# A two-layer graph network on one core: the index search of 36 of 50 edge groups moves into the second layer's loop

## The chip, the cores and the metric

The kernel runs on one core of a Trainium2 chip. The metric is the device time of one execution in microseconds. Engines are named as in the profile: PE (TensorE, with PEld for its weight loads), DVE (VectorE), ACT (ScalarE), POOL (GpSimd) and SP (SyncE). POOL issues the indirect DMAs (gathers and scatters of rows), SP all other DMAs.

## What is computed

Two layers of message passing over 50,000 nodes of 128 values and 25,000 edges, which are sorted by destination. Cut to what matters:

```python
h  = relu(layernorm(x))
# layer 0: attention over the edges of each destination
hs, rh = h @ w.T, edge_attr @ w_r.T
e   = leaky_relu(s_src[src] + s_dst[dst] + s_rel)        # one score per edge
a   = exp(e - segment_max(e, dst)[dst]);  a /= segment_sum(a, dst)[dst]
agg = segment_sum(a[:, None] * (hs[src] + rh), dst)
x1  = x + relu(where(deg > 0, agg + hs @ loop_w, hs))
# layer 1: continuous-filter convolution
h1  = relu(layernorm(x1))
W   = ssp(ssp(edge_attr @ w1.T + b1) @ w2.T + b2)        # ssp = softplus - log 2
out = x1 + segment_sum((h1[src] @ fc1_w.T) * W, dst)
```

## The kernel before

**Tiles and groups.** The edges lie in 197 tiles of 127 (row 0 of a tile carries on the sum of the tile before), four tiles to a group, 50 groups (the last has one tile). The nodes are 49 blocks of 1024 rows.

**First half, layer 0.** A loop over steps c = -1, 0, 1, ..., 56 on every engine. In step c PE turns and projects group c (sources, destinations, edge attributes) and a block of nodes; DVE makes the statistics of c+2 and normalizes part of c+1, ACT normalizes the rest of c+1 and empties PE's banks; the softmax of a batch of three groups passes through stages in steps c+1 to c+3 behind its last group, so that steps are of three kinds. Some seven steps behind, `sum_tile` (L784) adds up a group's attended rows, tile after tile: each tile's sum goes to one PSUM bank of the pair `CB`, ACT carries its row 0 on to the next tile (`carry`, L951), and DVE divides (`weights`, `invert`, `take_shares`) and writes x1 rows of the group's destinations (`finish_x1`, L1341). The sums of a group wait until the shares of the group before are taken, since both use the same banks. `store_x1` on SP writes the rows to `x_rows` behind the nodes. After step 49 no new group comes, and the steps 50 to 56 are a tail of sums.

**Nodes.** Four buffers `xn` go round: load (L419), statistics (L1185), normalize, product, `combine` (L1218) into the same buffer, two stores (L501), and then the next load into it, which SP issues when these stores have landed.

**The search.** For the second layer each edge needs the x1 row of its source. It is a row behind the nodes if the source is some edge's destination, else the node's own row. For a group, `mark_ahead` (L1234, twice) compares its source numbers, spread over the partitions (`srcb`, loaded by `load_src`), with the first destination of each tile; `distances` (L716), four products of 512 columns into bank 7 (`XB`), gives the distance of each source from each place of its tile; `mark_side` (L1242) clamps it; `counts` (L732) sums over the places into columns of `CB[0]`. In step c this runs for group c-2. `read_counts` and `find_x1_rows` (L1356 to L1374), ten DVE instructions that each wait for the one before, make indices `gx` of all 197 tiles from the counts, in step 53, with `split_bias` behind them (eight small instructions on the second layer's bias).

**Second half, layer 1.** POOL waits for the last store (`e_out`), for the nodes and for the indices, and then gathers the x1 rows of the groups (`gather_x1`, L607) into a ring of 12, and scatters finished groups (`scatter`, L614), 11 groups behind: gather of g+11 follows scatter of g. In DVE's step d stand, in this order: `add_sums(d-2)` (L1493), the newton steps and `select_again(d)`, `normalize_x1(d+1)` (L1501), `x1_stats(d+2)` (L1450), `second_filter(d)`, `messages(d)` and `first_filter(d+2)`. PE's step d: `second_filter(d)`, `turn_x1(d)`, `sum_again(d-1, 0)`, `first_filter(d+2)`, `sum_again(d-1, 1)`, `project(d)`, `sum_again(d-1, 2)` and `(d-1, 3)`. Two pairs of banks, `CB1`, take the sums of even and odd groups. All engines run their own instructions in order and wait on semaphores; there is no scheduler, the order is as the code has it.

Of the kernel before, what the change touches and what calls it, by code (L numbers as in the profile page):

```python
# [23 lines left out]
INDEX_LAG = 2  # L24
ACT_DST = 2
XS = 3
LEAD = 11
RING = 12
# [16 lines left out]
def gnn_kernel(nc, x, src, dst, ea, w, w_r, att_w, loop_w, fc1_w, w1, b1, w2, b2, out):  # L45
# [29 lines left out]
    summed_at = {s: g for g, s in sum_step.items()}  # L75
    END = max(summed_at) + 2

# [22 lines left out]
    with ctx:  # L100
# [45 lines left out]
        excol = sb("excol", [P, 2 * HT])  # L146
        stats = sb("stats", [P, 2, LT, 6])
# [55 lines left out]
        drow = sa("drow", [P, EG], U16)  # L203
        srcb = sa("srcb", [P, EG], U16)
        ahead = sa("ahead", [P, 2, EG], BF16)
        side = sa("side", [P, EG], BF16)
# [20 lines left out]
        fin_y = sc("fin_y", [P, TILES], I32)  # L227
        fin_k = sc("fin_k", [P, TILES], I32)
        fin_c = sc("fin_c", [P, TILES], I32)
        fin_m = sc("fin_m", [P, TILES], I32)  # L230
        fin_q = sc("fin_q", [P, TILES], I32)
        fin_f = sc("fin_f", [P, TILES])
        fin_a = sc("fin_a", [P, TILES])
# [16 lines left out]
        TB1, FC, FB1, FB2, CB1 = bank[0], bank[1], bank[2], bank[3], bank[4:8]  # L250
        COUNT0 = 2 * DX

        def sums_at(j, rows=slice(0, P), width=DX):
            return CB[j % 2][rows, (j // 2) * DX:(j // 2) * DX + width]

        def sums1_at(g, j, rows=slice(0, P)):
            return CB1[2 * (g % 2) + j % 2][rows, (j // 2) * D:(j // 2 + 1) * D]
# [51 lines left out]
        dr_in = sem("dst_row_loaded")  # L309
# [69 lines left out]
        def _(sp):  # L379
# [94 lines left out]
            def load_rows(g):  # L474
                if g is not None:
                    wait(sp, s_sel, tiles_to(g))
                    sp.dma_start(drow[:, 0:nt(g) * P], tile_row(mirror_dram, g).partition_broadcast(P)).then_inc(dr_in, 16)
# [26 lines left out]
            def store_x1(g):  # L504
                if g is not None:
                    sp.wait_ge(s_xo, g + 1)
                    sp.dma_start(x1_edges[:, tiles_to(g):tiles_to(g + 1), :],
                                 xdst[:, tiles_to(g):tiles_to(g + 1), :]).then_inc(e_out, 16)

            load_fresh(0)  # L510
            for c in range(FIRST, END + 1):
                load_rows(summed_at.get(c + 1))
                store_x1(summed_at.get(c - 1))
# [112 lines left out]
        def _(pe):  # L626
# [157 lines left out]
            def sum_tile(g, j):  # L784

                if g is None or j >= nt(g):
                    return
# [253 lines left out]
        def _(dve):  # L1041
# [366 lines left out]
            for c in range(FIRST, END):  # L1408
                before, after = summed_at.get(c - 1), summed_at.get(c + 1)
                weights(before)  # L1410
                if c == GE + INDEX_LAG + 1:
                    read_counts()
# [136 lines left out]
```

## Time and profile before

| | |
|---|---|
| three runs | 1183.18 us median (1181.19 to 1189.02) |
| the profiled execution | 1179.88 us, span 1178.1 us |
| busy share of the span | PE 69%, PEld 57%, DVE 77%, ACT 67%, POOL 65% |
| DMA | 199.56 MB, mean 169 GB/s |
| indirect DMAs of POOL | four lines of 197 each, 187.4 to 194.6 us busy a line |
| POOL's longest idle time | 88.9 us ahead of the first x1 gather |

The shares are means over two halves with different limits. The page's slices show DVE at nine tenths or more through most of the first half and at six or seven tenths later, POOL at seven tenths through the second half. A POOL at seven tenths issues without a pause: each of its DMAs is followed by 0.3 us that the profile calls issue.

### The profile page before, as it was taken

To read this page: it belongs to the slowest core of one execution; us is meant where nothing else is said; L and a number is where in the kernel's file an instruction comes from. 1 tells how busy PE (TensorE), PEld (TensorE's weight loads), DVE (VectorE), ACT (ScalarE), POOL (GpSimd) and SP (SyncE) were. 2 spreads that over 40 slices of the span, in tenths; PEclk is the share of its full clock that TensorE was granted. 3 is DMA by queue.
4 is the path that set the end of the run, shared out by engine and by line. 5 is a ranking of instruction groups with operands and counts; after the bars stand their busy time and mean duration, and the time that the engine had idled before them with its cause. 6 is when DMAs were issued, how large, how long until landed. Compare 5 with 4: busy or idle time off the path is not lost. (4 is left out here: it accounts for less than half of the span.)

```text
span 1178.1 us, 21451 instructions
## 1 busy us (share of the span) xinstructions
PE 814.9 (69%) x5377; PEld 675.7 (57%) x5377; DVE 910.0 (77%) x3801; ACT 791.1 (67%) x2095; POOL 765.0 (65%) x810
## 2 busy tenths in 40 slices
PE   3688787788878788878875377766666665767620
PEld 2577776777767677767763155545555444555520
DVE  6788999999999999999977498886666665666720
ACT  2899889798888898978961277775555555555520
POOL 6777756566666666656300377777777777777774
PEclk9999989999998999999995599998888888787865
DMA  5588888787878788888751233333332233223210
GB/s 162 191 272 261 270 252 267 249 284 251 276 231 274 236 271 267 252 277 256 263 176 62 81 105 102 100 101 85 88 86 82 79 86 88 85 86 86 67 41 28
DMA packets 138728, 199.56 MB, mean 169 GB/s; under 512 B 23890, under 2 KB 94679, under 8 KB 138608
## 3 DMA queue, kind: packets, MB, share of 16 engines
q1 hardware_dynamic: 113392, 149.31, 39.3%
q0 software_dynamic: 25216, 48.88, 14.6%
q8 instruction: 47, 0.77, 0.3%
q14 instruction: 73, 0.60, 0.2%
HBM read 110.50 MB, written 90.42 MB: 171 GB/s over the span
## 5 line engine op out<-in xcount | busy, mean ns | idle before, releaser
L607 POOL DMA_INDIRECT x1s<-x_rows,gx x197 | 191.1, 970 | 148.6 <-DMA x_rows<-xdst 88.9
L577 POOL DMA_INDIRECT xs<-in_x,gsrc x197 | 187.4, 951 | 132.9 <-ACT snorm L911 80.5
L614 POOL DMA_INDIRECT out_x<-xdst,sidx x197 | 194.6, 988 | 60.0 <-issue 60.0
L583 POOL DMA_INDIRECT xdst<-in_x,gdst x197 | 188.8, 959 | 60.0 <-issue 60.0
L901 ACT ACTIVATE nnorm<-xn,nmr,rstd 128x128 f32<-128x128 f32 x392 | 161.1, 482 | 4.4 <-DVE nmr L1177 4.4
L712 PE MATMUL bank<-src_w,hT 128*128 128x128 f32 x784 | 112.3, 288 | 71.6 <-DVE xn L1218 68.3
L864 PE MATMUL bank<-msg,same 128*128 128x128 f32 x394 | 92.8, 322 | 83.4 <-ACT msg L1022 79.0
L864 PEld LDWEIGHTS bank<-msg,same 128*128 128x128 f32 x394 | 69.6, 219 | 135.0 <-issue 133.2
L712 PEld LDWEIGHTS bank<-src_w,hT 128*128 128x128 f32 x784 | 99.4, 199 | 79.8 <-issue 55.6
L939 ACT ACTIVATE hT<-bank 128x512 f32<-128x512 f32 (+1 forms) x198 | 111.7, 584 | 34.1 <-PE bank L666 29.9
L1450 DVE BATCH_NORM_STATS2 stats<-x1s 128x6 f32<-128x128 f32 x197 | 42.9, 280 | 114.8 <-DMA x1s<-x_rows,gx 114.8
L791 PE MATMUL bank<-mg,sel 128*128 128x129 f32 x394 | 90.0, 313 | 14.4 <-DVE mg L1338 9.4
L891 ACT ACTIVATE ln_v<-var,eps_col 128x4 f32<-128x4 f32 (+2 forms) x101 | 29.8, 295 | 90.0 <-DVE var L1156 90.0
L1185 DVE BATCH_NORM_STATS2 stats<-xn 128x6 f32<-128x128 f32 x392 | 79.7, 273 | 11.6 <-DMA xn<-in_x 11.5
L958 ACT COPY mg<-bank 1x129 f32<-1x129 f32 x196 | 48.5, 248 | 57.9 <-PE bank L791 56.1
L1022 ACT COPY msg<-bank 1x128 f32<-1x128 f32 x196 | 48.3, 246 | 52.8 <-DVE msg L1474 29.0
L911 ACT ACTIVATE snorm<-xs,nmr,rstd 128x128 f32<-128x128 f32 x197 | 81.4, 490 | 2.4 <-DVE nmr L1177 2.4
L854 PE MATMUL bank<-w_t,act 128*128 128x128 f32 x394 | 80.4, 368 | 0.0
L703 PE MATMUL bank<-src_w,hT 128*128 128x129 f32 x394 | 76.9, 277 | 3.1 <-ACT mg L949 3.1
L791 PEld LDWEIGHTS bank<-mg,sel 128*128 128x128 f32 x394 | 65.8, 209 | 19.1 <-issue 15.4
L704 PE MATMUL bank<-rel_w,eaT 128*128 128x129 f32 x394 | 76.4, 276 | 0.0
L844 PE MATMUL bank<-eaT,w_t 128*128 128x512 f32 (+1 forms) x100 | 69.6, 789 | 7.6 <-DMA eaT<-edge_attr_transposed 4.5
(197 smaller groups left out, 2286.7 us busy)
## 6 DMA issues: line engine op xcount, KB each, us to landing
xn<-in_x SPq DMA_DIRECT2D x49, 512.0 KB
x_rows<-xn SPq DMA_DIRECT2D x49, 512.0 KB
out_x<-xn SPq DMA_DIRECT2D x49, 512.0 KB
edge_attr_transposed<-eaT SPq DMA_DIRECT2D x49, 256.0 KB, 5.4
drow<-mirrored_dst SPq DMA_DIRECT2D x98, 128.0 KB, 3.3
x_rows<-xdst SPq DMA_DIRECT2D x49, 256.0 KB
eaT<-edge_attr_transposed SPq DMA_DIRECT2D x49, 256.0 KB
eab<-in_edge_attr SPq DMA_DIRECT2D x48, 256.0 KB
```

What stands on the lines that cost most here:

```text
L577: pool.indirect_dma_start(xs[:, b, t, :], None, x, bass.IndirectOffsetOnAxis(gsrc[:, k:k + 1], 0)).then_inc(got_src[b], 16)
L583: pool.indirect_dma_start(xdst[:, k, :], None, x, bass.IndirectOffsetOnAxis(gdst[:, k:k + 1], 0)).then_inc(got_dst[b], 16)
L607: pool.indirect_dma_start(x1s[:, r, t, :], None, x1_rows, bass.IndirectOffsetOnAxis(gx1[:, k:k + 1], 0)).then_inc(got_x1[r], 16)
L614: pool.indirect_dma_start(out, bass.IndirectOffsetOnAxis(sidx[:, k:k + 1], 0), xdst[:, k, :], None, bounds_check=N - 1, oob_is_err=False). ...
L712: last = pe.matmul(NB[:, t * D:(t + 1) * D], hT[:, 2 + half, t * P:(t + 1) * P], src_w[:, 0:D], start=True, stop=True)
L791: pe.matmul(sums_at(j), sel[:, g % 2, j, :], mg[:, g % MGS, j, :], start=True, stop=True).then_inc(s_sum, 1)
L854: last = pe.matmul(FB2[:, t * D:(t + 1) * D], act1[:, g % 2, t * P:(t + 1) * P], w2_t[:, :], start=False, stop=t == n - 1)
L864: pe.matmul(sums1_at(g, j), same[:, g % 2, j, :], msg[:, g % 3, j, :], start=True, stop=True).then_inc(s_sum1, 1)
L901: act.activation(nnorm[:, t, :], xn[:, g % 4, t, :], ACT.Identity, bias=nmr[:, b, t:t + 1], scale=rstd[:, b, t:t + 1]).then_inc(s_nn, 1)
L911: act.activation(snorm[:, t, :], xs[:, g % XS, t, :], ACT.Identity, bias=nmr[:, b, i:i + 1], scale=rstd[:, b, i:i + 1]).then_inc(s_ns, 1)
L939: act.activation(to, TB[(turned(g, i) - 1) % 2][:, 0:n], ACT.Copy if i == 2 else ACT.Relu).then_inc(s_te, 1)
L1185: v.bn_stats(stats[:, c % 2, t, :], xn[:, g % 4, t, :]).then_inc(s_stat, 1)
```

## The change

- In the first half only groups 0 to 13 are searched: in the steps 2, 6, ..., 38 and 48 to 51. The loop now ends with step 54. The search of the 14 groups' indices stands in step 54, behind the last `finish_x1`; `split_bias` in step 52.
- Groups 14 to 49 are searched in the second half, group 14+d in step d: `mark_ahead` between the newton steps, `mark_side` at the end of DVE's step, `distances(14+d)` and `counts(13+d)` on PE ahead of the fourth sum, `load_src` and `load_parts` in SP's loop. The counts go to bank 6, and six groups' indices are made at a time, at the steps 7, 13, ..., 37.
- `sum_again` keeps one pair of banks, so the sums of a group wait for `add_sums` of the group before, no longer of the one before that.
- The lead of the gathers is 8 groups and not 11, the ring has 9 places. A gather waits for the indices of its batch.
- The last sums: groups 45 and 46 in step 51, 47 in step 52, 48 and 49 in step 53. 45, 47 and 49 use the banks `TB`, the others `CB`, and a sum waits only for the shares of the group before the last. `drow` has two buffers.

```diff
-INDEX_LAG = 2
+INDEXED = 14
+INDEX_BATCH = 6
-LEAD = 11
-RING = 12
+LEAD = 8
+RING = 9
...
-    summed_at = {s: g for g, s in sum_step.items()}
+    summed_at = {s: (g,) for g, s in sum_step.items() if s <= GE}
+    PAIRED = max(g for gs in summed_at.values() for g in gs) + 1
+    assert batches[-1][0] == GE - 2 and PAIRED == GE - 5
+    summed_at.update({GE + 1: (PAIRED, PAIRED + 1), GE + 2: (PAIRED + 2,), GE + 3: (PAIRED + 3, PAIRED + 4)})
     END = max(summed_at) + 2
+
+    index_steps = [2 + 4 * i for i in range(INDEXED - 4)] + [END - 7 + i for i in range(4)]
+    index_at = {c: g for g, c in enumerate(index_steps)}
+    find_batches = [list(range(i, min(i + INDEX_BATCH, GE))) for i in range(INDEXED, GE, INDEX_BATCH)]
+    find_at = {gs[-1] - INDEXED + 2: gs for gs in find_batches}
...
-        TB1, FC, FB1, FB2, CB1 = bank[0], bank[1], bank[2], bank[3], bank[4:8]
+        TB1, FC, FB1, FB2, CB1 = bank[0], bank[1], bank[2], bank[3], bank[4:6]
+        COUNTS = bank[6]
...
+        def sum_banks(g):
+
+            return TB if g >= PAIRED and (g - PAIRED) % 2 == 0 else CB
...
@@ sync, the second half
                     sp.dma_start(eaT2[:, b, 0:n], ea_dram[g, :, 0:n]).then_inc(et_in[b], 16)
+                    if g >= 2:
+                        load_src(INDEXED + g - 2)
+                        load_parts(INDEXED + g - 2)
                     wait(sp, s_sel1, g - 1)
@@ gpsimd
-            pool.wait_ge(s_idx, 10)
...
                 wait(pool, s_n1, tiles_to(g + 1 - RING) if g >= RING else 0)
+                pool.wait_ge(s_idx, 10 * (1 if g < INDEXED else 2 + (g - INDEXED) // INDEX_BATCH))
@@ tensor
-                wait(pe, s_at, tiles_to(g))
-                pe.matmul(sums_at(j), sel[:, g % 2, j, :], mg[:, g % MGS, j, :], start=True, stop=True).then_inc(s_sum, 1)
+                wait(pe, s_at, tiles_to(g) if g < PAIRED else tiles_to(g - 1))
+                pe.matmul(sums_at(g, j), sel[:, g % 2, j, :], mg[:, g % MGS, j, :], start=True, stop=True).then_inc(s_sum, 1)
...
-                counts(c - INDEX_LAG - 1, shared)
+                if c - 1 in index_at:
+                    wait(pe, s_at, tiles_to(shared))
+                    counts(index_at[c - 1], CB[0], COUNT0)
...
-                    wait(pe, s_add1, added(g - 2) if g >= 2 else 0)
-                    pe.matmul(sums1_at(g, j), same[:, g % 2, j, :], msg[:, g % 3, j, :], start=True, stop=True).then_inc(s_sum1, 1)
+                    wait(pe, s_add1, added(g - 1) if g >= 1 else 0)
+                    pe.matmul(sums1_at(j), same[:, g % 2, j, :], msg[:, g % 3, j, :], start=True, stop=True).then_inc(s_sum1, 1)
...
                 sum_again(d - 1, 2)
+                if d > 0:
+                    if d > 1 and (d - 1) % INDEX_BATCH == 0 and INDEXED + d - 1 < GE:
+                        wait(pe, s_idx, 10 * ((d - 1) // INDEX_BATCH) + 1)
+                    counts(INDEXED + d - 1, COUNTS, 0)
+                distances(INDEXED + d, 0)
                 sum_again(d - 1, 3)
@@ vector, the first half
-                if c == GE + INDEX_LAG + 1:
-                    find_x1_rows()
+                if c == END - 3:
                     split_bias()
+                if c == END - 1:
+                    dve.wait_ge(s_tp, LAST_TURN)
+                    read_counts(0, INDEXED, CB[0], COUNT0)
+                    find_x1_rows(0, INDEXED)
@@ vector, the second half
                 add_sums(d - 2)
+                if d in find_at:
+                    found_now = find_at[d]
+                    read_counts(found_now[0], found_now[-1] + 1, COUNTS, 0)
+                    find_x1_rows(found_now[0], found_now[-1] + 1)
...
                     if k == 0:
                         select_again(d)
+                    if k == 1:
+                        mark_ahead(INDEXED + d, 0)
+                    if k == 2:
+                        mark_ahead(INDEXED + d, 1)
...
                 first_filter(d + 2)
+                mark_side(INDEXED + d)
```

The order of the instructions shows it at three places. DVE in a step of the first half, before, from the newton steps to the selections (`ahead` and `side` are the search):

```order
249 L1239 TENSOR_SCALAR ahead<-srcb,firsts 100x512
250 L1171 TENSOR_SCALAR newt<-newt 128x16
251 L1239 TENSOR_SCALAR ahead<-srcb,firsts 100x512
252 L1174 TENSOR_TENSOR rstd<-guess,newt 128x16
...
266 L1156 SCALAR_TENSOR_TENSOR var<-var,mdif 128x16
267 L1247 TENSOR_SCALAR side<-bank,low,high 128x512
268 L1304 TENSOR_SCALAR sel<-drow,dcol,excol 128x128 x4
```

and the same stretch of a step without a search in the changed kernel, still ahead of the first sums (so without `sel`):

```order
142 L1211 SCALAR_TENSOR_TENSOR newt<-var,newt 128x16
143 L1215 TENSOR_SCALAR newt<-newt 128x16
144 L1218 TENSOR_TENSOR rstd<-guess,newt 128x16
...
156 L1200 SCALAR_TENSOR_TENSOR var<-var,mdif 128x16
157 L1262 SCALAR_TENSOR_TENSOR xn<-bank,xn 128x512
```

Three instructions are gone from the step, and nothing else in it has moved. DVE in the changed kernel, a step of the second half, from its filters to the normalized rows:

```order
1523 L1509 SCALAR_TENSOR_TENSOR act<-bank,b_col,soft 128x512
1524 L1291 TENSOR_SCALAR side<-bank,low,high 128x512
1525 L1544 TENSOR_TENSOR xdst<-xdst,bank 128x2x128 x2
1526 L1208 TENSOR_TENSOR newt<-guess 128x4
1527 L1533 TENSOR_TENSOR same<-drow,dcol 128x512
1528 L1211 SCALAR_TENSOR_TENSOR newt<-var,newt 128x4
1529 L1283 TENSOR_SCALAR ahead<-srcb,firsts 100x512
1530 L1215 TENSOR_SCALAR newt<-newt 128x4
1531 L1283 TENSOR_SCALAR ahead<-srcb,firsts 100x512
1532 L1218 TENSOR_TENSOR rstd<-guess,newt 128x4
```

`side` stands between the first filter's result and the adds (`xdst`) of the next step, the two `ahead` between the newton steps. PE in the same steps:

```order
1264 L868 MATMUL bank<-fc_t,h1T 128x128 x4
1265 L896 MATMUL bank<-msg,same 128x128
1266 L763 MATMUL bank<-one_bf,side 128x1 x4
1267 L752 MATMUL bank<-ahead,steps 128x512
1268 L753 MATMUL bank<-ahead,steps 128x512
1269 L754 MATMUL bank<-ahead,steps 128x512
1270 L755 MATMUL bank<-ahead,steps 128x512
1271 L896 MATMUL bank<-msg,same 128x128
```

Counts and distances stand between the third and the fourth sum of a group (L896), which stood next to each other.

## Rows read from the trace of the kernel before

**Rows 1.** Windows: stretch, length; PE, PEld, DVE, ACT, POOL busy; clock, DMA, GB/s

```profile
111.60:601.90 490.30, 398.13 (x3162) 354.96 (x3162) 463.31 (x2067) 423.69 (x1193) 296.38 (x311) 0.96 0.81 258
720.00:1130.00 410.00, 274.60 (x1339) 209.95 (x1337) 274.62 (x1020) 237.25 (x560) 312.80 (x320) 0.85 0.30 85
```

**Rows 2.** Windows of three steps in a row, columns as in rows 1

```profile
458.53:470.44 11.91, 9.43 (x80) 8.15 (x78) 11.59 (x53) 10.29 (x29) 8.84 (x10) 1.00 0.86 276
470.44:482.65 12.21, 9.39 (x79) 8.31 (x78) 11.95 (x54) 10.62 (x30) 7.66 (x9) 1.00 0.82 258
482.65:493.31 10.66, 8.83 (x75) 8.08 (x75) 10.51 (x49) 9.92 (x28) 6.30 (x8) 1.00 0.86 284
```

**Rows 3.** DVE's groups, 111.6 to 601.9: count, busy us, mean ns, idle before

```profile
L1185 DVE BATCH_NORM_STATS2 stats<-xn 128x6 f32<-128x128 f32 x312 | 63.4, 273 | 9.4 <-DMA xn<-in_x 9.3
L1247 DVE TENSOR_SCALAR side<-bank,low,high 128x512 bf16<-128x512 f32 x41 | 33.0, 805 | 0.6 <-PE bank L730 0.4 <-issue 0.3
L1239 DVE TENSOR_SCALAR ahead<-srcb,firsts 100x512 bf16<-100x512 uint16 x82 | 30.0, 369 | 0.3 <-issue 0.3
```

**Rows 4.** Timeline of DVE (start, duration), the second `ahead` of a step

```profile
411.56 0.35 DVE L1239 TENSOR_SCALAR ahead<-srcb,firsts 100x512 bf16<-100x512 uint16 x1
411.82 0.17 DVE L1174 TENSOR_TENSOR rstd<-guess,newt 128x16 f32<-128x16 f32 x1
```

**Rows 5.** Timeline of SP's queue, the load into a freed node buffer

```profile
410.45 0.33 SPq L419 DMA_DIRECT2D xn<-in_x  x1
```

**Rows 6.** Timeline of DVE: `combine` of that buffer, statistics of its load

```profile
400.65 0.68 DVE L1218 SCALAR_TENSOR_TENSOR xn<-bank,xn 128x512 f32<-128x512 f32 x1
...
415.46 0.28 DVE L1185 BATCH_NORM_STATS2 stats<-xn 128x6 f32<-128x128 f32 x1
```

**Rows 7.** Timeline of DVE in the tail

```profile
644.31 0.26 DVE L1364 TENSOR_SCALAR fin_k<-fin_y 128x197 int32<-128x197 int32 x1
...
647.50 0.21 DVE L1385 CAST bias_part<-bias 3x128 bf16<-3x128 f32 x1
...
659.86 0.29 DVE L1346 SCALAR_TENSOR_TENSOR xdst<-mg,xdst 128x128 f32<-128x128 f32 x1
```

**Rows 8.** Timeline of ACT in the tail: carries, with its idle time before

```profile
643.60 0.26 ACT L958 COPY mg<-bank 1x129 f32<-1x129 f32 x1 [2.94 <-PE bank L791]
...
647.08 0.26 ACT L958 COPY mg<-bank 1x129 f32<-1x129 f32 x1 [0.91 <-PE bank L791]
652.68 0.26 ACT L958 COPY mg<-bank 1x129 f32<-1x129 f32 x1 [5.35 <-PE bank L791]
```

**Rows 9.** Timeline of POOL: first x1 gather, first scatter, last scatter

```profile
661.97 0.94 POOL L607 DMA_INDIRECT x1s<-x_rows,gx  x1 [88.87 <-DMA x_rows<-xdst]
...
717.80 1.01 POOL L614 DMA_INDIRECT out_x<-xdst,sidx  x1 [0.31 <-issue]
...
1166.44 0.97 POOL L614 DMA_INDIRECT out_x<-xdst,sidx  x1 [0.30 <-issue]
```

**Rows 10.** Timeline of DVE, second half: adds of groups 0 and 10, statistics

```profile
690.17 0.75 DVE L1493 TENSOR_TENSOR xdst<-xdst,bank 128x256 f32<-128x256 f32 x2 [0.19 <-ACT msg L1022]
...
764.79 0.75 DVE L1493 TENSOR_TENSOR xdst<-xdst,bank 128x256 f32<-128x256 f32 x2 [0.46 <-ACT msg L1022]
...
863.97 0.87 DVE L1450 BATCH_NORM_STATS2 stats<-x1s 128x6 f32<-128x128 f32 x4 [3.44 <-DMA x1s<-x_rows,gx]
```

**Rows 11.** Timeline of PE at the start of the second half

```profile
678.16 2.05 PE L844 MATMUL bank<-eaT,w_t 128*128 128x512 f32 x2
680.00 1.92 PE L836 MATMUL bank<-fc_t,h1T 128*128 128x128 f32 x8
```

**Rows 12.** PE's groups, 111.6 to 601.9, columns as in rows 3

```profile
L727 PE MATMUL bank<-ahead,steps 102*128 102x512 bf16 x41 | 15.6, 381 | 0.0
```

**Rows 13.** The page's groups of POOL: second half, first half; columns as in rows 3

```profile
L607 POOL DMA_INDIRECT x1s<-x_rows,gx x197 | 191.1, 970 | 148.6 <-DMA x_rows<-xdst 88.9
L577 POOL DMA_INDIRECT xs<-in_x,gsrc x197 | 187.4, 951 | 132.9 <-ACT snorm L911 80.5
```

More of the change, by code:

```diff
@@ L146, in gnn_kernel @@
         excol = sb("excol", [P, 2 * HT])
+        srcb = sb("srcb", [P, EG], U16)
+        ahead = sb("ahead", [P, 2, EG], BF16)
+        side = sb("side", [P, EG], BF16)
         stats = sb("stats", [P, 2, LT, 6])
@@ L202, in gnn_kernel @@
         sel = sa("sel", [P, 2, ET, P])
[L203 to L206, printed above, removed]
+        drow = sa("drow", [P, 2, EG], U16)
         score = sa("score", [P, 2, 2, BATCH * ET])
@@ L714, in node_half, with distances @@
                     last.then_inc(s_nh, 1)
-            def distances(g):
-                if 0 <= g < GE:
+            def distances(g, softmax_read):
+                if g is not None and g < GE:
                     n = nt(g) * P
@@ L977, in _ @@
                 evict(c, 1)
-                carry(gc, 0)
+                for g in gc[0:1]:
+                    carry(g, 0)
                 evict(c, 2)
@@ L989, in _ @@
                 evict(c, 4)
-                carry(gc, 3)
+                for g in gc[0:1]:
+                    carry(g, 3)
+                for g in gc[1:]:
+                    for j in range(nt(g)):
+                        carry(g, j)
                 evict_pair(c, 3)
@@ L1234, in mark_ahead @@
             def mark_ahead(g, h):
-                if 0 <= g < GE:
+                if g is not None and g < GE:
                     n = nt(g) * P
@@ L1242, in mark_side @@
             def mark_side(g):
-                if 0 <= g < GE:
+                if g is not None and g < GE:
                     n = nt(g) * P
@@ L1424, in _ @@
                         between(k)
-                finish_x1(before)
+                for g in before[0:1]:
+                    finish_x1(g)
+                for g in before[1:]:
+                    weights(g)
+                    invert(g)
+                    take_shares(g)
+                    finish_x1(g)
                 normalize(c + 1)
@@ L1432, in _ @@
                 step_moments(c + 2)
-                mark_side(c - INDEX_LAG)
-                select(after)
+                mark_side(index_at.get(c))
+                for g in after:
+                    select(g)
                 combine(c, 0)
```

218 lines of the change are left out of this document (114 added, 104 removed).

## The prediction

> **What bounds the kernel now.** I read the busy time by window first, then single steps, then the lines of the engine that is full, then the waits and the timeline where two engines meet. In the first half, from step 7 to step 48, the window view shows DVE busy 463.3 of 490.3 us, ACT 423.7, POOL 296.4 [rows 1]. Those 490.3 us are 41 steps of 11.96 us (the window runs from one `finish_x1` to another, 41 later), so a step holds 11.30 us of DVE and 10.33 us of ACT. DVE sets the pace. Step by step the same shows with its three kinds, which the softmax stages make: 11.91, 12.21 and 10.66 us long with 11.59, 11.95 and 10.51 us of DVE and 10.29, 10.62 and 9.92 us of ACT [rows 2]. DVE idles 0.15 to 0.32 us in each. In the second half it is POOL: its first x1 gather starts at 661.97, its last scatter at 1166.44 [rows 9]; 394 indirect DMAs stand in that stretch, 1.284 us each, so one group (8 of them) takes about 10.24 us. DVE is busy 274.6 of 410 us there, PE the same [rows 1], and DVE waits 3.44 us in a step for rows that POOL has yet to fetch [rows 10]. Between the halves is a tail of 60 us, from 601.90 to 661.97, in which nothing is full and a chain of sums, carries and divisions is followed.
>
> **First half: 36 searches leave.** A search is on DVE two `mark_ahead` and one `mark_side`. The groups of lines give 369 ns and 805 ns [rows 3], but DVE overlaps the end of one instruction with the next: after an `ahead` of 0.35 us at 411.56 the next starts at 411.82 [rows 4]. So an `ahead` takes 0.26 us and a `side` 0.805 - 0.08 = 0.72, together 1.24 us a step. DVE would fall to 11.30 - 1.24 = 10.06 us a step. ACT loses nothing and has 10.33 us. So the cover runs out: behind DVE stands ACT, 0.27 us higher. By kind: DVE 10.35, 10.71 and 9.27 against ACT 10.29, 10.62 and 9.92 [rows 2]; with 0.3 us of idle time on the fuller one I get 10.65, 11.0 and 10.2, a gain of 1.26, 1.2 and 0.45, mean 0.97. Two engines nearly equally full wait for each other now and then, so I take **0.9 us**. Its bounds: 1.24 if ACT never holds anything, 0.4 if what is late next costs as much again as DVE's present idle time (0.66 us a step). 36 steps lose the search; the steps 2, 6, ... 38 and 48 to 51 keep one. 36 x 0.9 = **-32 us** (-14 to -45).
>
> PE loses four products and four counts in those steps; it is busy 398.1 of the 490.3 us [rows 1], nothing is taken for it. SP loses two loads in each, `srcb` (128 KB) and the parts.
>
> A second thing stands close behind: the node buffers. Four are in turn; `combine` is through with one at 401.33 (400.65 + 0.68) [rows 6], the load behind them is issued only when its two stores have landed, 410.45 [rows 5], and the statistics of that load start at 415.46 [rows 6]. From `combine` to statistics that is 14.1 us, and it must fit into one step and the statistics of the gathered rows ahead of them. All waits of that kind cost 9.3 us in 41 steps [rows 3], so it is just fast enough now. A shorter step tightens it by 0.9 us; it gains back about 0.5 us, as `srcb` and its issue no longer stand before the stores on SP. I put the rest into the 0.9 and not beside it. The doubled `drow` lets the row loads go a step earlier; DVE's view of waits has no sum for them that counts, so 0.
>
> **Tail.** PE's sums and ACT's carries alternate there, four to a group: ACT idles 0.91 us between two carries of a group, 2.94 us where the shares of the group before are taken in between (2.0 more), and 5.35 us where DVE also runs the search of all 197 tiles and `split_bias`, from 644.31 on [rows 7, 8]: another 2.4 us on the path. The change takes these 2.4 out: the search comes last, and `split_bias` (step 52) lies beside the sums of 48. Paired banks let the sums of 46 and of 48 start without the shares of 45 and 47, twice 2.0. Against it: in step 51 PE does the softmax transposes behind four more sums, DVE takes the shares of 45 and 46 only after them, and the counts of step 52 wait for these shares, so ahead of the sums of 47 I count 5.6 us of waiting instead of 2.0; and DVE builds two groups of selections in step 50 ahead of work that is waited for, 1.0. 2.4 + 4.0 - 3.6 - 1.0 = 1.8: **-2 us** (-6 to +3).
>
> The search of the first 14 groups (10 dependent instructions on 56 columns) stands at the very end, behind the `finish_x1` of 659.86 + 0.29, beside the last store, after which POOL starts at 661.97 [rows 7, 9]: 1.8 us of cover. The nine that run today take (647.50 - 644.31) / 9 = 0.35 us each on 197 columns [rows 7]. No row shows 56 columns; one of 16 columns lasts 0.17 us [rows 4], with the step to the next 0.2. Between these ends the ten are 2.0 to 3.5, so 0.2 to 1.7 us show; I take **+0.5**, as 56 columns are the smaller size.
>
> **Second half.** A DVE step gets 1.24 us, and six times 10 small instructions on 24 columns (2.0 to 3.5 us as above, 0.4 a step in the mean). In the steady state it has 3.44 us of idle time in each step [rows 10]: hidden. At the start, where POOL is ahead, the adds of group 0 and group 10 are at 690.17 and 764.79 [rows 10], 7.5 us a step. With all of the new work that becomes at most 9.1, under 10.24. The lead of eight makes POOL ask for the first add after 8 groups of gathers, 8 x (717.80 - 661.97) / 11 = 40.6 us behind the first gather, instead of 55.8 [rows 9]; the add is there after 28.2, 12 us sooner. POOL stays full, and a different order of the same 394 DMAs ends at the same time: 0. The rows for group 14 are asked for 40.6 + 6 x 10.24 + 5.1 = 107 us behind the first gather; DVE has found them in step 7, some 28 + 5 x 9.1 + 3 = 77 us behind it. Then what of POOL's own speed? The two `ahead` stand beside its DMAs now. Bounds: 0, and 72 x 0.26 = 19 us if POOL stands still during each. In the first half the same marks stood beside gathers that took 951 ns, while the gathers of the second half took 970 without them [rows 13]: nearer to nothing, I take **+2.5 us**.
>
> On that pair of rows a rule can be set: the Trainium skill, SBUF — State Buffer, SBUF: two separate sides, says that GpSimd can't write the descriptors of its DMAs while VectorE runs an instruction in a two-port mode, the loser being blocked for the whole instruction. By that rule the sum would have up to the 19 us above in place of 2.5; the trace's 951 ns [rows 13] agree with little of it.
>
> **Sum.** -32 - 2 + 0.5 + 2.5 = -31 us. The profiled execution took 1179.9 us (span 1178.1 and 1.8 around it), so the changed kernel's would be 1149. The median of the three runs is 1183.2, 3.3 higher: **1152 us**.
>
> **The rivals.**
> *The pace is held by what is next* (13%): ACT with its own waits, or the node buffers' loop. For it: ACT is only 0.27 us under DVE's new load, the buffers have next to no slack. Against it: the third kind of step already runs at 10.66 with the same ACT work and the same buffers [rows 2]. Gain 0.4 a step: 1183 - 14 + 1 = 1170.
> *DVE's full 1.24 us comes out* (11%): ACT's waits shrink with the rest. 1183 - 45 + 1 = 1139.
> *POOL is slowed by the marks* (8%), the 19 us at full price: 1152 - 2.5 + 19 = 1169. For it: a POOL DMA beside the second half's DVE work is 19 ns longer than one of the first half, so something of DVE's work reaches POOL. Against it: in the first half the marks themselves stood beside the 951 ns [rows 13]. By the page's rule this would be the case.
> *Slower than before* (6%): one pair of sum banks closes a loop in the second half. The sums of group d-1 now wait for `add_sums` of d-2, which stands on DVE behind the `mark_side` of d-1, which waits for the distances on PE, which stand behind three of the four sums of d-2. In series, with the long products that rows of the start show: four sums with carries 4.7 (4 x 1.17, the pace of [rows 8]), the products between them 2.05 and 1.92 [rows 11], four distance products at 0.38 [rows 12], 1.5, adds 0.75 [rows 10], `mark_side` 0.72, and a `first_filter` of the adds' size, 0.75: 12.4 us. 36 x (12.4 - 10.24) - 12 of lead = 66, so 1218. It decides from a step of 11.4 us on, where it eats the 31 us. Against it: the granted clock is 0.85 in the mean there [rows 1], which takes the loop to about 9.
> *The change doesn't do what it says*: POOL waiting for indices. The 30 us between 77 and 107 exclude it but for 1%, counted among the 6.
>
> **How the numbers follow.** Forecast 62%, own range 1141 to 1163. The range with the first three rivals: 1137 to 1172; it leaves out the slower case and the ends of the others. One per cent, 12 us, is about what can be told from no change: faster means under 1171. Faster: 0.62 + 0.11, half of the 13 and most of the 8, so 0.85. Same 0.09. Slower 0.06.
>
> **What would show it.** `finish_x1` pitch: 11.9 in steps with a search, near 11.0 without; ACT over 93% busy there, DVE under. First x1 gather near 628. POOL's 394 DMAs still 1.28 to 1.29 us apart, without a wait for `xdst` or `gx` of more than 2 us. Wrong would be: ACT still under 90% with steps over 11.5 (then see DVE's waits for `xn`); POOL waiting for L1493's add in the second half (the bank pair); indirect DMAs of over 1.0 us in the mean (the port).

## The result, and the profile after

The changed kernel takes 1151.62 us, median of four runs (1149.11 to 1153.48); the kernel before, run beside it, 1185.64 (1181.19 to 1189.02). The ratio is 0.971, with a 95% interval of 0.967 to 0.976: 34 us less in the medians. The execution that was profiled took 1150.03 us with a span of 1147.9, so against the profiled 1179.9 of before it is 29.9 us less. Where they came from, in those two executions:

| stretch | before | after | difference | predicted |
|---|---|---|---|---|
| start to the first `finish_x1` | 111.6 | 111.3 | -0.3 | } -32 |
| 41 steps, `finish_x1` #0 to #41 | 490.3 | 459.7 | -30.6 | } |
| #41 to the last `finish_x1` | 58.0 | 55.1 | -2.9 | -2 |
| last `finish_x1` to the first x1 gather | 2.1 | 3.4 | +1.3 | +0.5 |
| first x1 gather to last scatter (starts) | 504.5 | 507.1 | +2.6 | +2.5 |

The window view of the 41 steps in after, with the columns of [rows 1]:

```profile
111.30:571.00 459.70, 368.85 (x2899) 335.74 (x2898) 428.41 (x1970) 417.60 (x1194) 296.96 (x311) 0.97 0.81 266
```

DVE has 34.9 us less to do in these steps. The stretch is only 30.6 us shorter, so DVE's idle time rose by 4.3 us, from 27.0 to 31.3. ACT runs the same instructions; its busy time is 6.1 us less. DVE is now busy for 93.2% of the stretch and ACT for 90.8%; in [rows 1] it was 94.5 and 86.4%. Three steps in a row without a search, to set beside [rows 2]:

```profile
483.40:494.60 11.20, 8.67 (x72) 7.93 (x70) 10.87 (x51) 10.39 (x31) 8.07 (x9) 1.00 0.87 274
494.60:505.10 10.50, 8.63 (x71) 7.91 (x69) 9.69 (x47) 10.14 (x30) 6.96 (x9) 1.00 0.86 287
505.10:516.00 10.90, 8.59 (x72) 7.88 (x70) 10.51 (x51) 10.07 (x30) 8.23 (x9) 1.00 0.88 297
```

In the first and third DVE is still the fuller engine, in the middle one ACT is. The 41 steps hold eight searches where there were 41. DVE's waits in them (the line that waited, for what; us in total, times, longest), first of after:

```profile
DVE xn L1262 <- PE bank L737: 6.1, 6, 2.0
DVE newt L1208 <- ACT guess L930: 5.2, 10, 0.6
DVE stats L1229 <- DMA xn<-in_x: 5.2, 6, 1.6
```

and the wait for ACT in the kernel before:

```profile
DVE newt L1164 <- ACT guess L893: 1.7, 5, 0.6
```

Waits for ACT went from 1.7 to 5.2 us and those for PE's products from 2.8 to 6.1. Those for the node loads were 9.3 [rows 3] and are 5.2 in this pair of executions.

POOL's timeline (columns of [rows 9]) has the first gather, the first scatter and the last:

```profile
629.47 0.94 POOL L632 DMA_INDIRECT x1s<-x_rows,gx  x1 [85.50 <-DVE gx L1414]
...
670.31 1.01 POOL L639 DMA_INDIRECT out_x<-xdst,sidx  x1 [0.30 <-issue]
...
1136.59 0.97 POOL L639 DMA_INDIRECT out_x<-xdst,sidx  x1 [0.30 <-issue]
```

The first gather is released by `gx`, the last step of the search at the end, and no longer by the store of x1. The first scatter comes 40.8 us behind it and waits for no add; the 394 DMAs are 1.290 us apart in place of 1.284.

### The profile page after: what moved, and what is told of

Its sections match the earlier page's. It is cut to its first block and busy times, and to the rows that moved or that the text cites. A ratio compares the mean times of both kernels' runs of the same rounds, so it can differ in the third digit from the quotient of the medians.

```text
span 1147.9 us, 21509 instructions
## 1 busy us (share of the span) xinstructions
PE 826.4 (72%) x5377; PEld 673.2 (59%) x5377; DVE 919.5 (80%) x3861; ACT 786.6 (69%) x2095; POOL 767.8 (67%) x810
## 5 line engine op out<-in xcount | busy, mean ns | idle before, releaser
L632 POOL DMA_INDIRECT x1s<-x_rows,gx x197 | 193.7, 983 | 145.3 <-DVE gx L1414 85.5
L896 PEld LDWEIGHTS bank<-msg,same 128*128 128x128 f32 x394 | 75.2, 226 | 119.2 <-issue 107.5
L896 PE MATMUL bank<-msg,same 128*128 128x128 f32 x394 | 96.3, 332 | 57.1 <-ACT msg L1066 34.2
L815 PE MATMUL bank<-mg,sel 128*128 128x129 f32 x394 | 90.8, 315 | 35.1 <-DVE mg L1378 21.8
L728 PE MATMUL bank<-src_w,hT 128*128 128x129 f32 x394 | 79.9, 285 | 5.1 <-ACT mg L986 5.1
L876 PE MATMUL bank<-eaT,w_t 128*128 128x512 f32 (+1 forms) x100 | 72.9, 822 | 9.3 <-DMA eaT<-edge_attr_transposed 6.1
L886 PE MATMUL bank<-w_t,act 128*128 128x128 f32 x394 | 77.0, 355 | 0.0
```

Source lines behind the costliest of these rows:

```text
L632: pool.indirect_dma_start(x1s[:, r, t, :], None, x1_rows, bass.IndirectOffsetOnAxis(gx1[:, k:k + 1], 0)).then_inc(got_x1[r], 16)
L728: pe.matmul(o, hT[:, 0, tile], src_w[:, :], start=True, stop=False)
L815: pe.matmul(sums_at(g, j), sel[:, g % 2, j, :], mg[:, g % MGS, j, :], start=True, stop=True).then_inc(s_sum, 1)
L896: pe.matmul(sums1_at(j), same[:, g % 2, j, :], msg[:, g % 3, j, :], start=True, stop=True).then_inc(s_sum1, 1)
```

## The experiments

All were timed beside the kernel before on their own chip, whose median was 1185.3 us in the first four, 1184.3 in the next four and 1182.2 in the last four. The changed kernel run once more in the last group gave 1151.66, but the kernel before moved by 3.5 us between the groups, so a difference of less than some 3 us between two groups says nothing.

**How good is one profile?** The changed kernel again, unchanged.

> The changed kernel itself once more, timed beside the next three on the same chip, as the measure that they are held against. Expected 1151.6 us (1149 to 1154) by its first four runs; and, since the pitch of the POOL queue in the second half was 1.2904, 1.2941 and 1.2907 us in three kernels whose second half is the same or does less, a stretch from the first gather to the last scatter anywhere from 505 to 509 us, and that without any difference in the code.

It took 1151.66 us (1146.91 to 1157.95, six runs), ratio 0.974 (0.971 to 0.977). The execution that was profiled was the longest of the six, and its 41 steps took 5.4 us more than in the first profile, 465.1 us with the same instructions. DVE's waits for node loads were 9.2 us there and not 5.2. Of the kernels below, five more have exactly this first half up to #41; the seven executions took 459.7, 465.1, 462.3, 459.0, 461.9, 462.8 and 451.6 us, mean 460.4. The two profiles with the old first half (before, and `lead_bank` below) took 490.3 and 486.1, mean 488.2. By these profiles the 33 searches that left the steps are worth 28 us, 0.84 each. That is rather too little: the two old executions lay 3 to 6 us under the medians of their kernels, the seven new ones 1.8 us over theirs in the mean. The medians of whole kernels differ by 34 us in the first pair above and by 30.5 in the last group, and the stretches outside the 41 steps sum up to nearly nothing in the profiled pair. So the price of a search there is 0.84 to 1.0 us. The stretch from first gather to last scatter was 508.6 us.

**Is it the search, and in proportion?** Searches in every second step of the first half, 12 more of them, 24 left in the second half.

```diff
-INDEXED = 14
+INDEXED = 26
-    index_steps = [2 + 4 * i for i in range(INDEXED - 4)] + ...
+    index_steps = [2 + 2 * i for i in range(INDEXED - 4)] + ...
```

> The changed kernel with 26 groups searched in the first half (22 in the steps 2, 4, ..., 44) and 24 in the second. Theory (each search taken out of a first-half step is worth 0.8 to 0.96 us, each step by itself): 12 searches back, +10 to +11.5 us, 1162. Rival (the gain has been used up early, because another wait caps it, as the node buffers): under +4 us. Second half: POOL's pitch falls from 1.290 towards 1.284 us by a third of the difference.

Measured: 1161.53 us (1158.40 to 1162.79), ratio 0.980 (0.977 to 0.983). That is 9.9 us over the changed kernel for 12 searches, **0.83 us each** (0.6 if the ratios to the kernel before are compared with those of the repeat, 0.980 and 0.974); the 41 steps hold 11 of them and took 471.9 us in the one profile, 11.5 over the mean of 460.4. The stretch of POOL was 506.5. The rival, under 4 us, is out: each search taken out goes on paying, and no cap shows down to eight in 41 steps. Three counts of searches with this noise don't show an exact proportion.

**Which engine holds the steps?** One tile of each group's target normalisation goes from ACT to DVE, in the kernel before and in the changed one.

```diff
-ACT_DST = 2
+ACT_DST = 1
```

> The kernel before, with one tile of destination rows a step normalized by DVE instead of ACT (ACT keeps one of four, not two). Theory (DVE sets the pace of the first half at 11.30 us a step, ACT has room): DVE gets 0.26 us a step more (a two-port instruction of 0.34 us, overlapped), 49 steps, +12 us, so 1196 to 1199 us. Rival (ACT or the node buffers already hold the pace as much as DVE): 0 to -10 us.

> The changed kernel with the same tile moved from ACT to DVE. Theory (in steps without a search DVE has about 10.1 and ACT 10.3 us, so they are level): DVE goes to 10.4, ACT to 9.9, and the time stays within 4 us of 1152. Rival 1 (ACT alone holds the pace now): about 0.3 us a step less, -10 us, 1142. Rival 2 (DVE still holds it alone): +12 us, 1164.

Before: 1188.12 us (1186.24 to 1191.04, ten runs), ratio 1.003 (1.001 to 1.004): 2.8 us slower, which is neither the 12 of the theory nor the rival's 0 to -10. After: 1153.05 (1149.61 to 1156.19), 1.4 over the changed kernel. The window view of the two, first of before with the edit, then of after with it:

```profile
115.20:610.40 495.20, 407.07 (x3162) 362.92 (x3162) 474.14 (x2108) 409.68 (x1152) 294.21 (x308) 0.94 0.79 255
```

```profile
109.90:568.00 458.10, 364.30 (x2900) 330.59 (x2898) 438.35 (x2011) 406.13 (x1153) 297.14 (x312) 0.99 0.82 266
```

In both, DVE has some 10 us more and ACT 11 to 14 less than without the edit. In the kernel before all three kinds of steps grew, by 0.38, 0.19 and 0.25 us in the medians, about the 0.26 that was expected. The whole stretch grew by 4.9 us against the profile of before and by 9.1 against that of `lead_bank`, which has the same first half, where 10.7 were expected. Waits for node loads (4.3 us here, 9.3 and 3.2 in those two) can't be what paid the rest back, since they differ as much without the edit. Why the medians of whole kernels show 2.8 us and no more stays open. In the changed kernel the stretch stayed the same (458.1 against 459.0 to 465.1 in six of the seven profiles, 451.6 in one): the two kinds of steps where DVE is the fuller grew, from 11.18 and 11.38 to 11.48 and 11.57 us, and those of the third kind, where ACT is, fell from 10.48 to 10.17. The kernel with ten searches shows the same with this edit below: its third kind takes 10.11 us for 10.46. So DVE led in every kind of step before; after, ACT leads in the third kind, and over the whole first half work can be shifted between the two with no gain or loss that shows. This rests on the steps by kind; the whole times, 2.8 and 1.4 us more, don't separate the two kernels.

**Does the one bank pair, or the lead of eight, cost anything by itself?** The kernel before with these two edits alone.

```diff
-LEAD = 11
-RING = 12
+LEAD = 8
+RING = 9
-            return CB1[2 * (g % 2) + j % 2][rows, ...]
+            return CB1[j % 2][rows, ...]
-                    wait(pe, s_add1, added(g - 2) if g >= 2 else 0)
+                    wait(pe, s_add1, added(g - 1) if g >= 1 else 0)
```

> The kernel before with only the lead of eight, the ring of nine and the one pair of sum banks of the change. Theory (POOL is full from the first gather on, the adds come 12 us sooner than they are asked for): 0, within 3 us of 1185, and no wait of POOL for the adds. Rival (the loop through one pair of banks): a second half longer by over 10 us.

Measured: 1183.70 us (1180.03 to 1185.75, ten runs), ratio 0.999 (0.998 to 1.001). POOL's stretch was 504.5 us, as before, and the first scatter came 40.8 us behind the first gather without a wait. So the lead and the bank pair cost nothing by themselves. The slower rival's loop of 12.4 us also goes through the distances and `mark_side`, which this kernel doesn't have in its second half. That the whole loop costs nothing is shown by the changed kernel, which has all of it: POOL never waits longer than 0.4 us there.

**How short may the lead be?**

```diff
-LEAD = 8
-RING = 9
+LEAD = 5
+RING = 6
```

> The changed kernel with a lead of five in place of eight in the second half and a ring of six buffers. Theory (the lead is slack: the adds take 10.2 us a step and POOL's own pace is 14.2 us a group of eleven DMAs, so that an add is never late): one wait of POOL of at most 5 us at the first scatters, then none; time +0 to +5 us, likeliest +1. Rival (a lead of five is too short for the chain gather, add, scatter, and POOL waits in every step): over 36 steps +10 us or more.

Measured: 1161.98 us (1160.72 to 1166.97), ratio 0.980 (0.976 to 0.984), 10.4 us over the changed kernel. My expectation missed, and its figure of "14.2 us a group of eleven DMAs" was wrong: a group is 4 DMAs of 1.28 us (5.1 us) while POOL only gathers or only scatters, and 8 (10.3 us) in between. POOL's timeline of this kernel:

```profile
664.58 1.07 POOL L639 DMA_INDIRECT out_x<-xdst,sidx  x1 [6.30 <-DVE xdst L1544]
...
1135.90 0.97 POOL L639 DMA_INDIRECT out_x<-xdst,sidx  x1 [3.42 <-DVE xdst L1544]
```

The first add is done 31 us behind the first gather; five groups of gathers fill 25 of them, so POOL waits 6.3. The other price is at the end, and I had not thought of it. There POOL only scatters, a group in 5.1 us, and DVE's adds come 8.3 and 7.7 us apart. With a lead of eight POOL has a stock of finished adds at that point (the last scatter starts 14.7 us behind the last add in the changed kernel); with five it has none and waits 3.42 + 2.86 + 0.6 us. Together 13.2 us, and the stretch is 520.9 us against 507.1 to 509.6. It is neither one wait at the start nor one in every step, as theory and rival had it: a queue that runs ahead at the start lives off that at the end.

**The tail.** The changed kernel with before's tail (one group a step, no paired banks).

```diff
-    summed_at = {s: (g,) for g, s in sum_step.items() if s <= GE}
+    summed_at = {s: (g,) for g, s in sum_step.items()}
-    summed_at.update({GE + 1: (PAIRED, PAIRED + 1), GE + 2: (PAIRED + 2,), GE + 3: (PAIRED + 3, PAIRED + 4)})
+    PAIRED = GE
-    index_steps = ... + [END - 7 + i for i in range(4)]
+    index_steps = ... + [GE - 2 + i for i in range(4)]
```

> The changed kernel with the tail of the kernel before: the last sums one group a step, none on paired banks, one step more, and the searches of the last four groups of the first half in steps as late as before. From the last finish_x1 of the window to the last of all it took 58.0 us before and 55.1 after. Theory (the paired tail is worth its 2.9 us, less 1.25 that came back at the search at the end): +1.6 to +3 us against the changed kernel, thus 1153.2 to 1154.6. Rival (the tail got shorter because fewer searches are in it, not by the paired banks): within 1 us of 1151.6.

Measured: 1152.98 us (1150.76 to 1154.43). The stretch from #41 to the last `finish_x1` took 56.8 us, and to the first gather 60.2, against 58.5 to 59.7 in seven profiles with the new tail. 1.4 us by the medians and 0.5 to 1.7 by the profiles lie just under the expectation of 1.6 to 3 or at its edge, and within what medians of four runs differ by; the paired banks are worth 2 us at most. The interval between two `finish_x1` that held the search of all tiles before, 9.1 us, is 6.4 with this tail, 2.7 less; earlier intervals are 1.6 longer in sum.

**What slows POOL in the second half?** First each mark cut to one column (the search of those groups is left out in this kernel: its rows of x1 are the source rows), then each mark made three times.

```diff
+                    n = n if g < INDEXED else 1
```

```diff
+                    for again in range(2 if g >= INDEXED else 0):
+                        v.tensor_scalar(idle[0:HT, 2 * h + again, 0:n], srcb[0:HT, 0:n], firsts[:, h:h + 1], None, ALU.is_ge)
```

> The changed kernel, but in the second half the marks of the search (two comparisons a step) are made of one column in place of the whole group, and the rows of x1 for those groups are taken from the source rows alone; that part of the search is left out. The POOL queue's pitch in the second half was 1.2836 us before and is 1.2904 us after, and the stretch from the first gather of x1 to the last scatter 504.5 and 507.1 us. Theory (the marks beside the POOL queue's DMAs cost those 2.6 us): pitch 1.284 to 1.286, stretch 504.5 to 505.5, whole time 2 us under the changed kernel. Rival (the marks cost nothing, the difference is another: the lead, the turned counts or chance): stretch 506.5 to 508, time within 1 us of the changed kernel's 1151.6.

> The changed kernel with each mark of the second half made three times, the copies into a buffer that nobody reads: 4 more comparisons of the same shape in each of the 36 steps. Theory (a mark costs the POOL queue 2.6 us / 72 = 0.04 us): stretch from first gather to last scatter 507.1 + 144 x 0.04 = 513 us, whole time +5 (0 to +8). Rival (each mark stops the POOL queue for its whole duration of about 0.26 us): +37 us, though then the marks of the change itself would have cost 19 us and not 2.6. Rival (chance): stretch within 1 us of 507.

With short marks: 1150.87 us (1146.06 to 1156.55), stretch 508.6 us, pitch 1.294. With three times the marks: 1151.62 (1149.29 to 1156.72), stretch 511.3, pitch 1.301. The first missed the theory's 504.5 to 505.5, and lies over the rival's 508 too. A mark of one column takes 0.21 us and not 0.35, so it thinned the suspect and did not remove it. The second shows a price of some 3 us for 144 more marks, 0.02 us each, far from 37. All fourteen profiles taken together are clearer than either: the three kernels without searches in the second half have 504.5, 504.7 and 504.5 us, the one with 24 has 506.5, eight with 36 to 40 (the short marks among them) have 507.1 to 509.6, the one with threefold marks 511.3 (the lead of five aside). The searches in the second half cost POOL some 3 us, then, whatever the single runs say.

How it happens can be seen in single DMAs. In the kernel before, 55 of the 394 DMAs overlap an instruction that builds `same`, the selection matrix; all 9 that take over 1.06 us are among these, and none of the 339 others. Two timelines of before, POOL's and DVE's:

```profile
720.41 1.36 POOL L614 DMA_INDIRECT out_x<-xdst,sidx  x1 [0.30 <-issue]
...
720.25 0.68 DVE L1482 TENSOR_TENSOR same<-drow,dcol 128x512 f32<-128x512 uint16 x1
```

And of after:

```profile
834.76 1.49 POOL L632 DMA_INDIRECT x1s<-x_rows,gx  x1 [0.30 <-issue]
...
834.75 0.69 DVE L1533 TENSOR_TENSOR same<-drow,dcol 128x512 f32<-128x512 uint16 x1
...
835.42 0.35 DVE L1283 TENSOR_SCALAR ahead<-srcb,firsts 100x512 bf16<-100x512 uint16 x1
```

A DMA that starts within 0.4 us behind the start of `same` takes 1.24 us in the mean (10 of them in before), one that starts elsewhere beside it 0.97 to 0.99. It is late by 0.39 us in the first case shown and by 0.52 in the second. The marks that follow in the second don't make the difference, the start does: the first DMA starts 0.17 us into `same`, the second 0.01. They end 0.84 and 0.82 us behind the end of `same`, and all 20 DMAs of before and after that are late beside it end 0.82 to 0.88 us behind it. They start 0.01 to 0.46 us into it; of 21 that start there one, at 0.01, is not late. Those that start 0.02 to 0.04 us ahead of it take 0.95 us and aren't late at all. So such a DMA is held at its start until the instruction ends, if the instruction came first.

The marks do the same on a smaller scale. One in after, and the mark beside it:

```profile
724.69 1.15 POOL L639 DMA_INDIRECT out_x<-xdst,sidx  x1 [0.30 <-issue]
...
724.65 0.35 DVE L1283 TENSOR_SCALAR ahead<-srcb,firsts 100x512 bf16<-100x512 uint16 x1
```

It starts 0.04 us into the mark and ends 0.84 behind the mark's end. In after 19 DMAs are over 1.06 us in place of 9: 11 of them beside `same`, six that start 0.04 to 0.13 us into a mark (1.07 to 1.15 us), two in a normalisation (`x1n`, 1.07 and 1.09). All DMAs together take 2.6 us longer than in before, the whole difference of the stretches. Counted against 0.97 us each, the 22 that start in a mark make about 1.1 us of it, and those that start in `same` and in `x1n` take 0.7 and 0.9 us more in sum than in before; DMAs that start in `side` (0.963 us in the mean) or in the search of the indices (0.95) pay nothing. With marks of one column the ten that start in a mark take 0.95 us: their price is gone. But 16 DMAs there are late beside `same` where after had 11, and that puts the stretch back at 508.6 us. How many DMAs fall into `same` depends on how the two engines' steps lie to each other; whether the search moves them there, or chance does, stays open.

**A better version?** Three kernels with no search left in the tail. The last indices are found, and `split_bias` done, behind the selections of an earlier step. A second thing differs in them: PE's late softmax products stand ahead of the second group's sums in a step, no longer behind them.

```diff
-INDEXED = 14
+INDEXED = 12
-    index_steps = [2 + 4 * i for i in range(INDEXED - 4)] + [END - 7 + i for i in range(4)]
+    index_steps = [2 + 4 * i for i in range(INDEXED)]
@@ tensor
                     sum_tile(g, 3)
+                softmax_late(c)
                 for g in gc[1:]:
                     for j in range(nt(g)):
                         sum_tile(g, j)
-                softmax_late(c)
@@ vector
+                if c == GE + 1:
+                    dve.wait_ge(s_tp, LAST_TURN)
+                    read_counts(0, INDEXED, CB[0], COUNT0)
...
+                if c == GE + 1:
+                    find_x1_rows(0, INDEXED)
...
-                if c == END - 1:
-                    ...
-                    find_x1_rows(0, INDEXED)
```

> The changed kernel with 12 searches in place of 14 in the first half, all in the steps 2, 6, ..., 46, so that none is left in the tail, and with the last indices found, and the bias split, earlier in the tail. Theory (the tail's four searches cost it DVE's waits of 2.5 and 2.5 us for the distances and part of its 5.4 us before the counts, and the search of all rows at the very end 1.25 us; the two in the window add 2 x 0.85): the tail from finish_x1 #41 to the first gather 58.5 -> 50 to 54 us, the window +1.7, together -3 to -6 us. Rival (the tail is held by the chain of the last sums and not by searches): tail within 1 us of 58.5 and the time +1 to +2.

> The same with 10 searches in the first half (steps 2, 6, ..., 38) and 40 in the second, whose rows are found four groups at a time in place of six so that group 10's are there before the POOL queue comes to them. Theory (a search taken out of the first half is worth 0.83 us, as the run with one search every second step measured, and one more in the second half nothing): 1.7 us under the kernel with 12, so -5 to -8 against the changed kernel. Rival (the first gathers of group 10 on, at about 696 us, wait for their rows): a wait of POOL of 2 us or more near 690 to 700 us, and no gain over the kernel with 12.

> The kernel with 10 searches in the first half and one tile of each group's target normalisation moved from ScalarE to VectorE (ACT_DST=1). With still fewer searches on DVE, ACT is the fuller engine in more of the steps (in the changed kernel's third kind of step ACT held it: 10.4 to 10.5 us, and 10.0 to 10.2 with this edit). Theory (engines level at about 10.3 us busy a step): within 3 us of the kernel with 10 searches, likeliest -1. Rival (DVE is still the bound everywhere): +0.26 a step, thus +10 us.

With 12: 1144.21 us (1135.59 to 1146.80, six runs), ratio 0.966 (0.963 to 0.970), 7.4 us under the changed kernel where 3 to 6 were expected. With 10 (and `INDEX_BATCH = 4`): **1139.11 us** (1130.53 to 1143.30), ratio 0.964 (0.961 to 0.967), 12.6 us under the changed kernel run beside it where 5 to 8 were expected. With 10 and `ACT_DST = 1`: 1140.55 (1135.71 to 1142.13), the same within 1.5 us, as the level engines had it.

The tail from #41 to the first gather was 46.4, 46.5 and 46.4 us in the three: 12 us less, where I had put 4.5 to 8.5. DVE's waits in it, of after from 571.0 to 629.5, and of the kernel with 10 from 562.8 to 609.4:

```profile
DVE side L1291 <- PE bank L755: 7.7, 4, 2.6
DVE zl L1319 <- PE bank L782: 3.5, 1, 3.5
DVE xn L1262 <- PE bank L737: 1.1, 1, 1.1
```

```profile
DVE xn L1262 <- PE bank L737: 2.7, 1, 2.7
DVE zl L1319 <- PE bank L782: 0.7, 1, 0.7
```

The waits of `side` and `zl` fall by 10.5 us, that of `xn` rises by 1.6. In the tail nothing covers a search: each of the four made DVE wait for the distances, 7.7 us in all, and the search of the indices at the very end showed with 1.25 us. The wait of `zl` is another matter. In after PE's product for it is made here:

```profile
607.90 0.17 PE L782 MATMUL bank<-ident,mrow 1*5 1x1 f32 x1
```

and in the kernel with 10 here:

```profile
588.12 0.16 PE L782 MATMUL bank<-ident,mrow 1*5 1x1 f32 x1
```

What it needs of DVE (`mrow`) was ready at 599.22 in after; it stood behind the four sums of group 46, which the moved `softmax_late` no longer puts ahead of it. So 2.8 of the 12 us may come from that order and not from the searches; no kernel has the one without the other. The longer intervals between the `finish_x1` are 9.9, 7.9, 9.5, 12.8 and 9.1 in after, 8.9, 6.3, 8.3, 8.4 and 6.4 without the searches; the one with the `zl` wait is the 12.8. And the gather is again released by the store of x1, not by `gx`.

POOL has no wait of 2 us or more later in the kernel with 10. Its 41 steps hold eight searches, as in after, so its lead over the kernel with 12 is two searches, 1.7 us by the price above; the medians say 5.1, and single runs of one kernel spread over 10.

## Why the prediction was right, and where it was not

- **The time**: 1152 forecast, 1151.6 measured, with a change of -31 forecast, -29.9 in the profiled pair and -34 in the medians. That the two times agree within 1 us is luck: the kernel before alone moved by 3.5 us from group to group.
- **36 x 0.9 = -32**: -30.9 in the profiled pair; 0.84 to 1.0 us a search by the profiles and medians, 0.83 by the run with 12 more. The size holds, in part because two misses cancel. DVE's relief was put at 1.24 us a search, 40.9 us for 33; 34.9 came, 1.06 each. Of the relief 11 us were to be lost to ACT and to mutual waits (1.24 less 0.9, 33 times); DVE's idle time rose by only 4.3. By kinds I had 1.26, 1.2 and 0.45; the steps without a search are shorter by 1.06, 0.85 and 0.29 in the medians (12.24, 12.23 and 10.77 before) and by 1.31, 0.70 and 0.54 in the means. The lower bound of 0.4 a step doesn't follow from the terms given for it: 1.24 - 0.66 is 0.58. I held the node buffers for a danger; the waits for their loads are 9.3 and 3.2 us in two profiles of the old first half and 1.9 to 9.2 in seven of the new, so they got no worse, and no run shows that they got better.
- **ACT stands next**: half right. I wrote that ACT would be over 93% busy in steps without a search, and DVE under. In those steps ACT has 10.26 of 11.12 us, 92%, and DVE 10.36, 93%. The cause is the first point: DVE fell less. DVE's waits for ACT did rise, from 1.7 to 5.2 us. But only in the third kind of step is ACT the fuller, and its fall from 10.48 to 10.17 us with `ACT_DST = 1` shows that ACT holds it.
- **Pitch**: 11.9 and near 11.0 forecast for steps with and without a search; 11.61 and 11.12 in the profile.
- **Tail, -2**: -2.9, inside its bounds, but its terms are off and cancel. The search taken out of the path was put at 2.4; the old tail without it is 1.1 us shorter in all (56.8 for 58.0). The paired banks were to lose 0.6 (4.0 - 3.6 - 1.0); they gain 0.5 to 1.7.
- **Search at the end, +0.5**: +1.25 (3.36 us from the start of the last `finish_x1` to the first gather, 2.11 before). The ten instructions were sized right: they start 0.24 us apart and take 2.4 us, where +0.5 stands for 2.3. What I left out is the way from the last of them to the gather. It ends at 628.69, and POOL starts at 629.47, 0.8 us later; I had counted the whole time up to the gather as cover.
- **Second half, +2.5**: +2.6, and over all profiles +2 to +5. The value was a choice between 0 and 19 and is right by luck. It is no price on each mark: only a DMA that starts 0.04 to 0.13 us into one is late, by up to 0.2 us, and that is 1.1 us of the 2.6 by the trace.
- By the rule of the Trainium skill, SBUF — State Buffer, SBUF: two separate sides, the sum would have had up to 19 us there. The late DMAs beside marks agree with it for a DMA's start: each is held until the mark has ended. So one sentence of my argument, that 951 ns agree with little of it, was too quick. The same section names, beside the two-port modes, a VectorE instruction with two SBUF inputs against a GpSimd one that reads SBUF; `same` has two such inputs and the DMA's indices lie in SBUF; the DMAs of 1.36 and 1.49 us beside it agree with a lock that is held to the end of the instruction, though no run shows that it is their reading of SBUF that waits. As a price on the stretch it is 2.6 us and not 19, as all but some twenty of the 394 DMAs start elsewhere.
- **First gather near 628**: 629.47. **First scatter** 40.6 us behind it: 40.8. **No wait of POOL over 2 us**: none.
- **Rivals**: pace held by what is next (1170), POOL at full price (1169), the bank pair (1218) fell: POOL never waited for an add, neither with the bank pair alone nor in the changed kernel. The full 1.24 us (1139) fell as well.

What I did not see at all: the four searches left in the tail, with the order of PE's products there, cost 12 us, more than any other term but the first. I had costed the tail by what the change altered in it and not asked what it left there.

## What to carry to other kernels

Work that one engine does for free in one stage costs its full length in another: move it to where that engine waits in every step, and out of the place where nothing covers it first (in the tail 2 to 3 us for a search, in the first half 0.8 to 1.0, in the second less than 0.1). When a full engine is relieved, take the relief from the busy time of whole windows and not from the length of instructions. A lead in a queue is a stock: it must cover the first result's delay at the start, and it is spent again at the end, where the queue is fast and its supplier is not.

A step that was not tried: in the profiles of after the steps of the third kind are no longer with a search (10.39 us) than without (10.48), so the ten that remain may be cheapest there.

## What I had not expected of the hardware

- An indirect DMA on POOL's queue takes 0.97 us. If it starts in the first 0.46 us of DVE's comparison of 128x512 uint16 with a broadcast column (0.68 us), it ends 0.82 to 0.88 us behind that instruction's end (20 of 21 DMAs), so that it takes up to 1.50 us; if it starts 0.02 to 0.04 us ahead of it, 0.95. A comparison of 0.35 us delays one that starts 0.04 to 0.13 us into it in the same way, to 1.05 to 1.15 us (7 DMAs of the changed kernel). DMAs that start in DVE's sums, filters and normalisations take 0.96 to 0.98 us in the mean.
- One and the same first half, instruction for instruction, took from 451.6 to 465.1 us in seven executions; DVE's waits for the node loads were 1.9 us in the fastest and 9.2 in the slowest. A single profile tells a term of 3 us only if it looks at single steps.
